# Two graph layers on eight cores: a new order of the opening work, and attention sums as columns

## The diff under test

The inputs `x`, `adj`, `adj_t` and the weights come in a layout where each partition's rows are contiguous, and the tiles of `W_V` and `W_O` come as one array with one DMA for each pair. TensorE's opening transposes are 34 instead of 23 and don't wait for the load of `x`. The first norm is made row tile by row tile. In turn 0 the fold's matmuls stand in other places, and half of the next item's features stand around the transposes of item 0's nodes. The four tiles of `att` are added on VectorE (3 additions an item); 4 matmuls with a column of ones give the sums as 4 columns, VectorE inverts 128 x 4 elements, TensorE spreads them and ScalarE copies the rows. GpSimd's subtractions for `h1_lo`, `u_lo`, most fold tiles and one of the weight tiles, its additions of `att`, and its residual addition are done on VectorE. `u` is no longer copied to `msg` by ScalarE. The statistics of the next item stand between the two halves of `z_low`, and its low part stands behind the inversion.

```diff
--- before.py
+++ after.py
...
         TURNS = B + 2
-        FOLD_EARLY, FOLD_LATE = (3, 2, 1), 0
-        WARM_UP = 23
+        FOLD_EARLY, FOLD_LATE = (1, 3, 2), 0
+        FOLD_ORDER = (1, 0, 3, 2)
+        POOL_FOLDS = (3,)
+        WARM_UP = 34
...
-                    sp.wait_ge(fold_tail_split if part else fold_split, DT)
-                    sp.dma_start(w_slot[k][part], weight.rearrange("(a t p) d -> a p t d", a=2, p=P)[part]
-                                 ).then_inc(w_loaded[k][part], 16)
+            sp.dma_start(xs[:, 0, 0], x[0, :, 0]).then_inc(x_head_loaded, 16)
+            sp.dma_start(xs[:, 0, 1], x[0, :, 1]).then_inc(x_loaded[0], 16)
+            sp.dma_start(adj_t_raw, adj_t).then_inc(adj_t_loaded, 16)
+            for d in range(DT):
+                sp.dma_start(raw[d], w_fold[d]).then_inc(fold_loaded[d], 16)
+            sp.dma_start(xs[:, 1], x[1]).then_inc(x_loaded[1], 16)
+            def load_weight(k, part, weight):
+                sp.wait_ge(fold_split[2 * k + part], 2)
+                sp.dma_start(raw[2 * k + part], weight[part]).then_inc(w_loaded[k][part], 16)
+            load_weight(0, 0, w_lang_t)
+            load_weight(0, 1, w_lang_t)
+            load_weight(1, 0, w_grav_t)
+            load_weight(1, 1, w_grav_t)
+            sp.dma_start(adj_off[:], adj).then_inc(adj_loaded, 16)
...
+                n, a_count, b_count = t + 1, t + 1, t
                 if t == 0:
-                    for d in range(DT // 2, DT):
-                        for n, (lo, hi) in enumerate(((wv_lo, wv_hi), (wo_lo, wo_hi))):
-                            pool.wait_ge(fold_hi_made, 2 * d + n + 1)
-                            nc.gpsimd.tensor_tensor(lo[:, d, :], w_slot[n][1][:, d % 2], hi[:, d, :].bitcast(F32),
-                                                    ALU.subtract).then_inc(fold_tail_split, 1)
-                if a > 0 and has_a:
-                    pool.wait_ge(att_made[0], a_count)
-                    nc.gpsimd.tensor_tensor(att_sum[:], att[:, 0, :], att[:, 1, :], ALU.add).then_inc(pair_summed[0], 1)
-                    for pair in range(2):
-                        pool.wait_ge(pair_summed[pair], a)
-                    nc.gpsimd.tensor_tensor(att_sum[:], att_sum[:], pair_sum, ALU.add).then_inc(att_summed, 1)
-                    pool.wait_ge(sum_hi_made, a)
-                    nc.gpsimd.tensor_tensor(sum_lo, att_sum[:], sum_hi.bitcast(F32),
-                                            ALU.subtract).then_inc(sum_split, 1)
+                    for d in POOL_FOLDS:
+                        fold_low(d)
                 if t == 0:
+                    pool.wait_ge(att_summed, 1)
                     weight_low_first(0)
-                if has_n:
-                    norm_terms(n_count)
-                if t == 0:
-                    weight_low_first(1)
-                if has_n:
...
-                if has_a and a > 0:
-                    pool.wait_ge(msg_made[0], a_count)
-                    if has_k:
-                        pool.wait_ge(stored[k % 2], 16 * (k // 2 + 1))
-                    nc.gpsimd.tensor_tensor(x2[:, a % 2, 0, :], xs[:, a % 2, 0, :], msg[:, 0, :],
-                                            ALU.add).then_inc(x2_made[0], 1)
-                if has_a:
-                    inverse_deviation(mv2, var2, rstd2, mv2_made, var2_made, rstd2_made, a_count)
-                if t == 0:
...
+                if t == 1:
+                    pool.wait_ge(ht_split[1], 1)
                     pool.wait_ge(adj_loaded, 16)
                     for ct in range(CT):
                         nc.gpsimd.affine_select(out=adj_off[:, ct, :], in_=adj_off[:, ct, :],
                                                 compare_op=ALU.not_equal, fill=0.0, base=P * ct, pattern=[[-1, C]],
                                                 channel_multiplier=1).then_inc(adj_off_made, 1)
+                if has_n:
+                    norm_terms(n)
+                if has_a:
+                    inverse_deviation(mv2, var2, rstd2, mv2_made, var2_made, rstd2_made, a_count)
...
             def mixed_copy(b, ct):
                 act.wait_ge(u_ready[ct], b + 1)
-                nc.scalar.activation(mixed_parts(b)[0][:, ct, :], bank[:, mixed_bank(b, ct), :], ACT.Copy)
-                if b + 1 < B:
-                    act.wait_ge(x2_made[ct], b + 2)
-                if b == B - 1:
-                    act.wait_ge(u_split[ct], b)
-                nc.scalar.activation(msg[:, ct, :], bank[:, mixed_bank(b, ct), :], ACT.Copy).then_inc(u_copied[ct], 1)
+                nc.scalar.activation(mixed_parts(b)[0][:, ct, :], bank[:, mixed_bank(b, ct), :],
+                                     ACT.Copy).then_inc(u_hi_made[ct], 1)
...
-                def sum_high():
-                    act.wait_ge(att_summed, a)
-                    if has_k:
-                        act.wait_ge(agg_ready[CT - 1], k_count)
-                    nc.scalar.activation(sum_hi, att_sum[:], ACT.Copy).then_inc(sum_hi_made, 1)
+                if t == 0:
+                    nc.scalar.activation(gate, gate, ACT.Exp, scale=-1.0).then_inc(exp_made, 1)
+                    nc.scalar.activation(sigma, sigma, ACT.Exp).then_inc(exp_made, 1)
+                    weight_high(0, 0)
+                    weight_high(0, 1)
+                def inverse_rows():
+                    act.wait_ge(inv_rows_ready, a_count)
+                    nc.scalar.activation(inv_sum[:], bank[:, 3, :], ACT.Copy).then_inc(inv_sum_made, 1)
...
+                if has_n and t > 0:
                     first_norm(n)
-                if t == LAST_A:
-                    z_high(1, 0)
-                if has_b and t != LAST_A:
-                    copy_y(0)
                 if has_a:
+                    inverse_rows()
                     for ct in range(CT):
                         act.wait_ge(msg_scaled[ct], a_count)
                         nc.scalar.activation(msg[:, ct, :], msg[:, ct, :], ACT.Relu,
                                              bias=bm_col[:, ct:ct + 1]).then_inc(msg_made[ct], 1)
                 if t == 0:
-                    fold_high_part(FOLD_EARLY)
-                    weight_high(1, 0)
-                    fold_high_part((FOLD_LATE,))
+                    first_norm(n)
+                    fold_high_part((1,))
                 if t == LAST_A:
+                    z_high(1, 0)
+                if has_b:
                     copy_y(0)
...
+            def norm_low(n):
+                for ct in range(CT):
+                    dve.wait_ge(h1_hi_made[ct], n + 1)
+                    low_part(h1_lo[:, ct, :], normed[:, ct, :], h1_hi[:, ct, :], h1_split)
...
             for ct in range(CT):
-                nc.vector.tensor_scalar(normed[:, ct, :], xs[:, 0, ct, :], rstd1[:, ct:ct + 1], shift1[:, ct:ct + 1],
+                if ct == 0:
+                    dve.wait_ge(x_head_loaded, 16)
+                else:
+                    dve.wait_ge(x_loaded[0], 16)
+                nc.vector.bn_stats(stats1[:, ct, :], xs[:, 0, ct, :]).then_inc(first_stats_made, 1)
+                dve.wait_ge(first_stats_made, ct + 1)
+                nc.vector.bn_aggr(mv1[:, ct, :], stats1[:, ct, :]).then_inc(first_mv_made, 1)
+            for ct in range(CT):
+                col = slice(ct, ct + 1)
+                dve.wait_ge(first_rstd_made, ct + 1)
+                nc.vector.scalar_tensor_tensor(out=shift1[:, col], in0=mv1[:, ct, 0:1], scalar=-1.0, in1=rstd1[:, col],
+                                               op0=ALU.mult, op1=ALU.mult).then_inc(first_shift_made, 1)
+                dve.wait_ge(first_shift_made, ct + 1)
+                nc.vector.tensor_scalar(normed[:, ct, :], xs[:, 0, ct, :], rstd1[:, col], shift1[:, col],
                                         ALU.mult, ALU.add).then_inc(first_scaled, 1)
+                if ct == 0:
+                    dve.wait_ge(adj_hi_made, 2)
+                    low_part(adj_t_lo[:, :, 0:C], adj_t_raw, adj_t_hi[:, :, 0:C], adj_lo_made)
...
                 def attention():
-                    dve.wait_ge(r_rows_copied, a_count)
+                    dve.wait_ge(slopes_made, a_count)
+                    if a == 0:
...
+                def attention_sum():
+                    dve.wait_ge(att_made[1], a_count)
+                    nc.vector.tensor_tensor(att_sum[:], att[:, 0, :], att[:, 1, :],
+                                            ALU.add).then_inc(half_summed, 1)
+                    nc.vector.tensor_tensor(pair_sum, att[:, 2, :], att[:, 3, :], ALU.add).then_inc(half_summed, 1)
+                    dve.wait_ge(half_summed, 2 * a_count)
+                    nc.vector.tensor_tensor(att_sum[:], att_sum[:], pair_sum, ALU.add).then_inc(att_summed, 1)
+                def mixed_low(b, ct):
+                    dve.wait_ge(u_hi_made[ct], b + 1)
+                    hi, lo = mixed_parts(b)
+                    low_part(lo[:, ct, :], bank[:, mixed_bank(b, ct), :], hi[:, ct, :], u_split[ct])
                 if has_b:
```

(193 more changed lines are left out.)

296 lines of the change are left out of this document (135 added, 161 removed).

## The computation

```python
h = maximum(layernorm(x), 0)
# first layer; wm is adj
q, k = einsum('c,bcn->bn', wq, h), einsum('c,bcn->bn', wk, h)
scores = leaky(q[:, None, :] + k[:, :, None], 0.01)
att = softmax(scores, axis=-1)
agg = einsum('bcn,bmn->bcm', h, att)
x = x + relu(einsum('oc,bcm->bom', wm, agg) + bm[None, :, None])
h = maximum(layernorm(x), 0)
# second layer; causal_mask is adj
z_l, z_g, v = h @ W_lang.T, h @ W_grav.T, h @ W_V.T
zn = z_l / maximum(norm(z_l), EPS)
A_l = maximum(zn @ zn.T, 0) * not_eye
A_g = exp(-maximum(sq + sq.T - 2 * z_g @ z_g.T, 0) / (2 * sigma**2)) * not_eye
K = w_l * row_stochastic(A_l * adj) + (1 - w_l) * row_stochastic(A_g * adj)
x = x + (K @ v) @ W_O.T
```

## Baseline

| what | before |
|---|---|
| time, median of 3 (lowest to highest) | 187.59 us (186.69 to 195.7) |
| the profiled execution's own time | 187.18 us |
| its span (slowest core; all cores 182.8 to 185.1) | 185.1 us |
| TensorE matmul busy | 167.4 us, 90% of the span |
| VectorE busy | 147.3 us, 80% |
| ScalarE busy | 89.2 us, 48% |
| GpSimd busy | 65.3 us, 35% |
| chain that ended last | PE 44%, DVE 38%, ACT 9%, POOL 3% |
| first matmul of the first product (L1156) | starts at 8.86 us |
| the 8 sum matmuls of item 0 | first starts at 25.31, last at 27.01 us |
| the attention's 4 operations, item 0 and item 1 | 3.89 us and 2.80 us in the chain |

### Profiler output for the unedited kernel

How to read it: one execution, slowest core, us unless ns; L and a number is a source line. 1 busy time by engine, 2 the same in 40 slices (tenths; PEclk the granted TensorE clock), 3 DMA queues, 4 the chain that set the end, 5 groups by cost and what they waited for, 6 DMA issues and landing times.

```text
span 185.1 us, 2794 instructions; the slowest of 8 cores (182.8 to 185.1 us)
## 1 busy us (share of the span) xinstructions
PE 167.4 (90%) x1055; PEld 149.3 (81%) x1055; DVE 147.3 (80%) x296; ACT 89.2 (48%) x156; POOL 65.3 (35%) x76
## 2 busy tenths in 40 slices
PE   1994999979898999999999968999899999997974
PEld 1983868869896987999889859999589799995753
DVE  1487989885999979987998699469986996237973
ACT  3365647853653736356807453175307345432610
POOL 1505669330164558102535590003702510005230
PEclk9997899999999999999999996999999999999999
DMA  5794484030000012000020000000020000000014
GB/s 148 223 303 120 115 181 160 0 115 2 4 0 0 0 22 95 0 0 4 2 83 31 4 2 0 0 4 0 0 113 0 0 4 0 4 0 0 0 57 170
DMA packets 5308, 9.08 MB, mean 49 GB/s; under 512 B 560, under 2 KB 1328, under 8 KB 5296
## 3 DMA queue, kind: packets, MB, share of 16 engines
q1 hardware_dynamic: 5152, 8.91, 15.9%
q10 hardware_dynamic: 144, 0.00, 0.0%
HBM read 6.82 MB, written 2.10 MB: 48 GB/s over the span
## 4 chain that ended last, share of the span: by engine, by line
PE 44%; DVE 38%; ACT 9%; POOL 3%; issue 2%; DMA 2%; POOLq 0%; DVEq 0%; ACTq 0%
PE bank L242 10%; PE bank L244 9%; PE bank L243 9%; PE bank L1004 8%; DVE att L883 7%; DVE att_lo L237 5%; DVE lang_grav L806 4%; DVE stats L696 3%; DVE x L938 3%; ACT normed L493 2%; ACT h_hi L493 2%; PE bank L1119 2%; PE bank L1120 2%; DVE z_lo L237 2%; PE bank L1156 2%
## 5 line engine op out<-in xcount | busy, mean ns | idle before, releaser
L242 PE MATMUL bank<-ht_hi,w_lo 128*128 128x256 f32 x128 | 36.8, 288 | 0.1
L244 PE MATMUL bank<-ht_hi,w_hi 128*128 128x256 f32 x128 | 36.2, 283 | 0.0
L243 PE MATMUL bank<-ht_lo,w_hi 128*128 128x256 f32 x128 | 36.0, 281 | 0.0
L242 PEld LDWEIGHTS bank<-ht_hi,w_lo 128*128 128x128 f32 x128 | 24.1, 188 | 0.4 <-DVE w_lo L237 0.3
L243 PEld LDWEIGHTS bank<-ht_lo,w_hi 128*128 128x128 f32 x128 | 24.3, 190 | 0.1
L244 PEld LDWEIGHTS bank<-ht_hi,w_hi 128*128 128x128 f32 x128 | 24.0, 187 | 0.0
L434 POOL TENSOR_TENSOR att_sum<-att 128x512 f32<-128x512 f32 x3 | 4.6, 1529 | 39.4 <-DVE att L883 39.4
L559 ACT ACTIVATE z_hi<-bank 128x512 fp32r<-128x512 f32 x16 | 9.4, 588 | 13.9 <-PE bank L244 13.9
L1120 PE MATMUL bank<-z_half,z_hi 128*128 128x256 f32 x64 | 15.5, 283 | 0.0
L1119 PE MATMUL bank<-z_hi,z_lo 128*128 128x256 f32 x64 | 15.5, 283 | 0.0
L926 DVE RECIPROCAL inv_sum<-bank 128x512 f32<-128x512 f32 x4 | 13.4, 3348 | 1.3 <-PE bank L1137 0.8
(11 more groups left out here) (163 smaller groups left out, 446.8 us busy)
## 6 DMA issues: line engine op xcount, KB each, us to landing
xs<-in_x SPq DMA_DIRECT2D x3, 512.0 KB, 4.1
y_gram<-in_w_v SPq DMA_DIRECT2D x4, 256.0 KB, 6.8
y_gram<-in_w_lang_t SPq DMA_DIRECT2D x2, 512.0 KB, 4.2
out_x<-x SPq DMA_DIRECT2D x2, 512.0 KB, 2.8
out_x<-x SPq DMA_DIRECT2D x3, 256.0 KB, 2.1
xs<-in_x SPq DMA_DIRECT2D x2, 256.0 KB, 3.3
lang_grav<-in_w_o_t SPq DMA_DIRECT2D x2, 256.0 KB, 7.0
x<-in_w_o_t SPq DMA_DIRECT2D x2, 256.0 KB, 9.2
```

The source lines that it names most:

```text
L242: nc.tensor.matmul(dst, lhs_lo, rhs_hi, start=(begins and n == 0), stop=False)
L243: nc.tensor.matmul(dst, lhs_hi, rhs_lo, start=False, stop=False)
L244: last = nc.tensor.matmul(dst, lhs_hi, rhs_hi, start=False, stop=(ends and n == len(pairs) - 1))
```

## Forecast, written ahead of the run

The prediction took TensorE, busy for 90% of the span, to bound the kernel, so waits had to give the gain: -1.5 - 1 - 1.2 - 0.5 - 1.5 + 1, about -5 us, to 182.6 us (177.5 to 187.5, 8 times in 10).

## Timing with the edit

New time over old: 0.953, so faster.

The changed kernel takes 178.23 us (178.19 to 178.45) against 187.31 us for the kernel before, both medians of 4 runs: 0.953 of the time, 95% interval 0.950 to 0.956, or 9.1 us less. In some executions the cores of a die run at a lower mean clock and the time is some per cent longer; the one of 195.7 us among the four of the kernel before is such, and the ratio leaves it out (the median before is then 187.03 us, and the gain 8.8 us). In the profiled executions the span of the slowest core fell from 185.1 to 176.5 us.

What follows compares the result with a forecast made beforehand.

Steps and rivals of the forecast that it cites:

- VectorE's own total: Later turns: VectorE loses four reciprocals of 3.35 us, gains additions, subtractions and residuals at about 0.7 us; total grows 4 to 5 us.
- the waits on the gram sums: TensorE's three later waits, 3.4 us; without GpSimd's slow steps, 1.5 us was taken off these and a later reduced-clock stretch together.
- the second clock loss: Reduced clock of 0.89 over 16 us, about 1.8 us lost; it shared one 1.5 us gain with TensorE's later waits.
- The fold's matmuls around the spreads of q and r, 1.5 us: Opening: these matmuls were to take 1.5 us off TensorE's 2.7 us wait for the exponentials behind q and k.
- The opening's clock, 1.2 us: Opening: 1.2 us was to come back of about 1.7 us lost at a reduced clock of 0.86 over 12 us.
- item 0's nodes, 1 us: Opening: 1 us was to come off TensorE's 1.3 us wait for item 0's normed nodes.
- the warm-up: Opening: the earlier first norm and warm-up were together to give 0.5 us.
- TensorE's work: Whole kernel: hardly any work removed; sum matmuls worth 3.3 us replaced by column sums and transposes, 0.7 to 0.9 us an item.
- The closing stage, 1 us more: Last turn: VectorE gets two or three subtractions of 0.7 us, perhaps 1 us of it in the closing chain.
- The strongest way to the other side: Three middle turns: VectorE, already 80% busy, becomes the bound; 1.5 us more in each, no opening clock gain, about 190 us.

## Afterwards

### Why the prediction was right, and where a step was wrong

The forecast was about 5 us less, 182.6 us with a range of 177.5 to 187.5, and faster by over 2% as the likeliest. The measured 178.23 us has the forecast sign and lies in the range, but only 0.7 us inside its lower end. The gain was 9.1 us, nearly twice the sum, so the width of the range held it and not the sum: its main cause had no term of its own.

**The main cause.** GpSimd's large operations slowed VectorE's operations beside them, and the change moved most of them away. With only GpSimd's large operations of the turns moved to VectorE in the kernel before (its opening, its row sums and its order kept), it took 179.41 us, ratio 0.961 (0.958 to 0.963), 7.3 us less; the whole change has 0.953. With GpSimd's operations given back in the later turns of the changed kernel, it took 187.59 us. Additions on GpSimd that nobody waits for cost the changed kernel 4.7 us, so the contention alone costs time. How much of the 7.3 us is contention, and how much GpSimd's own longer steps (1.53 us for an addition that takes 0.69 on VectorE) and the copies of `u` that ScalarE no longer makes, no run parts. In the kernel before GpSimd held 3% of the chain that ended last and VectorE 38%.

**The step that failed: VectorE's own total.** The prediction had VectorE grow by 4 to 5 us, at 0.7 us for each operation it takes over, less four reciprocals. It fell by 11.2 us, from 147.3 to 136.1. The size of an operation and their number, some 26, were right. What was missing is that the operations it already had became shorter, by some 16 us (an estimate: 147.3 with four reciprocals of 3.35 us out and 26 operations of 0.68 us in is some 152 us): four `att` operations of a later item took 1.91 us together instead of 2.90, `att_lo` 1220 ns instead of 1626, the product with `ident` 289 instead of 550 ns on average. The prediction saw GpSimd's operations only as slow steps of the chain, and gave 1.5 us to the waits on the gram sums (TensorE's waits for the products with `ident`) and the second clock loss together. Those waits (3.4 us) and that loss (1.8 us) went away in full, and the three stages behind item 0's mark, which is the start of the spread of its `cols` on TensorE, became 3.8 us shorter. The waits were gone as well in the kernel before with only the operations moved, all four long reciprocals still in it.

**The fold's matmuls around the spreads of q and r, 1.5 us.** The wait of 2.7 us went away, but hardly through them: with the fold's matmuls in the old places the changed kernel took 178.55 us, 0.3 us more (0.6 by the ratios to the kernel before), and TensorE waited 1.0 us. The other 1.7 us of the wait were two operations on 128 x 4 elements that took 0.82 and 1.30 us beside GpSimd and take 0.23 and 0.22 us without it.

**The opening's clock, 1.2 us, and item 0's nodes, 1 us.** The clock was 1.00 over 16 to 28 us, so 1.7 us came back; the wait for the normed nodes fell by 0.7 us. The first product starts 0.4 us earlier, for which 0.5 us had been taken with the warm-up. The nodes are turned 5.6 us earlier. The reciprocal had no term in the opening, and in the new order it has a price: with row sums and the reciprocal of 128 x 512 put back the changed kernel took 184.08 us, nearly all lost in turn 0, where the next item's statistics stand behind it. In the kernel before these statistics stood ahead of the reciprocal, which ended at 30.8 us, and ScalarE, busy with the next item's norm until 32.1 us, could not take the scaled messages sooner.

**TensorE's work.** It was to stay the same, and its busy time did (166.8 against 167.4 us). The columns with their transposes were put at 0.7 to 0.9 us an item, an estimate without a row behind it. From the start of the sums to the next matmul it is 0.8 to 0.9 us, and 0.35 us for the spread, so 1.2 to 1.3 us an item, some 0.4 us more. What that costs in time wasn't tested alone.

**The closing stage, 1 us more.** It stayed, 15.3 us against 15.2, but not because nothing happened there: in the kernel before with only GpSimd's operations moved it lasted 13.9 us. So the move shortened it by 1.3 us, and the rest of the change took that back; by what, no run shows.

**The strongest way to the other side,** VectorE as the bound of the middle turns, did not come up. Even with all reciprocals kept and the moved work added, VectorE was busy for 147.7 us, as before.

**The parts do not add.** In the changed kernel row sums with the long reciprocal cost 5.9 us, and GpSimd's operations in the later turns 9.4 us, together 15.3, but both at once 13.1 us. That is more than the whole gain of 9.1: the kernel then took 191.37 us, 4.6 us more than the kernel before. My reading, not tested further, is that each order is fitted to what the engines beside it do. The kernel before with the moved work gained 1.3 us up to item 0's mark and 6.1 us behind it; the changed kernel gained 4.9 us and 3.7 us. So the rest of the change is worth 1.2 us in all (179.41 to 178.23, or 1.5 us by the ratios): 3.6 us won in the opening and 0.3 us in two of the stages, and 2.8 us given back in the stage to item 2's mark (35.7 against 34.3 us) and in the closing one. Which part of the new opening wins the 3.6 us stays open, as the loads and the first norm were not tested.

### What to carry to other kernels

Before costing work moved from GpSimd to VectorE, compare the durations of one VectorE group with and without a GpSimd operation beside it; where they differ (here 0.29 and 1.32 us), the move can be free. Price a wait of TensorE with the clock that may follow it: here 1.6 us of waiting was followed by 3.5 us lost to the lowered clock, though another wait of 1.7 us was followed by none. When a change has several parts, test the largest alone in the old kernel, since taking parts out of the new one prices the order with them.

### What the runs showed of the hardware

- VectorE operations with two SBUF inputs that began while a large GpSimd operation ran were stretched to its end, or up to 0.6 us past it: a product on 128 x 128 elements took 1.32 us instead of 0.29, and an addition of 128 x 512 took 2.88 us instead of 0.68. Two operations on 128 x 4 elements went the same way (1.30 us instead of 0.22). One that had begun before GpSimd's kept its time (`att_lo`, 1.21 us). Operations that read a bank kept theirs (682 to 684 ns on average), and so did row statistics on SBUF (1.28 us for two).
- TensorE's granted clock fell from 2.4 GHz to its lower level of 1.2 GHz (0.50 in the windows) behind some waits and not behind others. It fell behind a wait of 1.6 us on the att sum (from 56 to 62 us, 3.5 us lost) and behind waits of 2.5 and 0.8 us (from 37.5 to 43.5 us, a mean of 0.68 over 9 us). It stayed at 1.00 behind a wait of 1.0 us in the opening and behind one of 1.7 us in the second turn of the changed kernel with GpSimd's operations given back. So the length of the wait alone does not tell. The Trainium skill, page "TensorE: Matmul & The Clock Gate", section "HAM oscillation — how this bites in real kernels", describes a kernel whose waits let the clock fall again and again. The trace agrees in kind: in the kernel before the clock fell behind two waits, of 2.7 and 1.9 us.
- VectorE's reciprocal of 128 x 512 elements took 3.35 us, five times an addition of that size (0.68 us); of 128 x 4 elements 0.18 us.
